# The first and the last group of a routed expert layer: where weight parts are made, when the next weights are fetched, and in what pieces rows are turned, split and finished

### What does this kernel compute?

```python
h = layernorm(x) * (1 + scale) + shift;  x = x + gate * attention(h)       # block 0, 16 heads of 16, masked
h = layernorm(x) * (1 + scale) + shift;  x = x + gate * gelu_mlp(h)
h = layernorm(x) * g + b + shift         # block 1, 16 heads of 64, q and k normalised
x = x + attention(h) @ Wout.T
tok  = x.reshape(8192, 256)
gate = softmax(tok @ Wgate.T)                          # 8 experts
vals, idx = top_k(gate.T, 1024)                        # every expert picks its 1024 tokens
g = layernorm(tok[idx]) * mlp_g + mlp_b
y = gelu(g @ fc1s[e].T + b1s[e]) @ fc2s[e].T + b2s[e]  # 256 -> 1024 -> 256
tok = tok.at[idx].add(y * vals)
```

### What was edited?

- The seventh round of each stage of the search tries two candidates and no longer four, by a last digit of three values.
- ScalarE makes the high parts of the first expert's first-layer weights in the fifth and sixth rounds, and VectorE their low parts in quarters, one in each of the last eight rounds. The low parts of the second layer's weights are made when all eight gathers of the first expert are issued.
- The fetch of the second expert's first weights waits until the first expert's gathers have landed.
- The moments of the first group wait for each gathered tile by itself; its rows are turned tile by tile, and split in two halves. The root of the second group goes ahead of the next gathers.
- In the last group, chunks of the second layer are put off: chunk 0 of all four tiles follows `up` 4, chunk 1 follows `up` 7, and then each tile goes through chunks 2 to 7 in one piece and is weighted and added to the output by itself. Further buffers hold the later chunks' gelu.

```diff
+LAST_RADIX = 3
...
-        b = unit * RADIX ** (STAGE - 1 - j % STAGE)
-        c[:, C_TRY + RADIX * j:C_TRY + RADIX * (j + 1)] = b, 2 * b, 0.5 * unit - 3 * b, 0.5 * unit - 4 * b, 0
+        ends = j % STAGE == STAGE - 1
+        b = unit * (1 if ends else LAST_RADIX * RADIX ** (STAGE - 2 - j % STAGE))
+        c[:, C_TRY + RADIX * j:C_TRY + RADIX * (j + 1)] = (
+            b, 2 * b, 0.5 * unit - (2 if ends else 3) * b, 0.5 * unit - 4 * b, 0)
...
+        def tries(i):
+            return 1 if i % STAGE == STAGE - 1 else 2
+
+        def tries_until(i):
+            return 2 * (i + 1) - (i + 1) // STAGE
...
-                for c in range(2):
+                for c in range(tries(i)):
                     nc.scalar.activation(junk_a[:, c, :], x[:, :], ACT.Sign, bias=tried(i)[:, 2 + c:3 + c],
                                          accum_out=cnt[:, 2 + c:3 + c]).then_inc(s["count_a"], 1)
-                if i < len(parts):
-                    table_part(*parts[i])
-            for n in range(4):
+                if 4 <= i < 6:
+                    experts.weights_ahead(act, i - 4)
+                else:
+                    table_part(*parts[i if i < 4 else i - 2])
+            for n in range(2, 4):
                 experts.weights_ahead(act, n)
             ls.own_numbers(act, 0)
...
@@ -1744,7 +1755,8 @@
-                        bass.IndirectOffsetOnAxis(g.rows[:, 0, c:c + 1], 0)).then_inc(g.gathered[h], 16)
+                        bass.IndirectOffsetOnAxis(g.rows[:, 0, c:c + 1], 0)).then_inc(g.gathered0[k] if h == 0 else g.gathered1, 16)
+                pool.sem_inc(s["issued"], 1)
...
-                for c in range(2):
...
+                if i >= 6:
+                    experts.low_quarter_ahead(dve, i - 6)
                 dve.wait_ge(s["counted"], i + 1)
-                nc.vector.scalar_tensor_tensor(flags[:, :], b_n[:, 0:RADIX - 1], 1.0,
-                                               cst[:, C_FULL:C_FULL + RADIX - 1], ALU.mult, ALU.is_ge,
+                width, full = 2 * tries(i), C_FULL + 2 - tries(i)
+                nc.vector.scalar_tensor_tensor(flags[:, 0:width], b_n[:, 0:width], 1.0,
+                                               cst[:, full:full + width], ALU.mult, ALU.is_ge,
                                                accum_out=dig[:, :]).then_inc(s["digit"], 1)
                 dve.wait_ge(s["digit"], i + 1)
                 dve.wait_ge(s["base"], i + 1)
...
-            for n in range(4):
-                experts.lows_ahead(dve, n)
+            dve.wait_ge(s["issued"], 1)
+            for n in range(2):
+                experts.low_w2(dve, 0, n)
             experts.moments_ahead(dve)
...
-                pe.wait_ge(s["count"], 2 * (i + 1))
-                pe.wait_ge(s["count_a"], 2 * (i + 1))
+                pe.wait_ge(s["count"], tries_until(i))
+                pe.wait_ge(s["count_a"], tries_until(i))
                 if i:
                     pe.wait_ge(s["digit"], i)
-                nc.tensor.matmul(b_n[:, 0:RADIX - 1], same[:, :], cnt[:, :], start=True, stop=True)\
+                counts = cnt[:, :].rearrange("p (a c) -> p a c", a=2)[:, :, 0:tries(i)]
+                nc.tensor.matmul(b_n[:, 0:2 * tries(i)], same[:, :], counts, start=True, stop=True)\
...
+        LAST = NI - 1
+
+        def spare(w, n):
+            return w[:, :, :].rearrange("p c m -> p (c m)")[:, 80 + n * GTOK:80 + (n + 1) * GTOK]
+        late_hi = [h_hi[:, 0, n, :] for n in range(DC)] + [spare(w1_hi[0], n) for n in range(DC)]
+        late_lo = [h_lo[:, 0, n, :] for n in range(DC)] + [spare(w1_lo[0], n) for n in range(DC)]
+        y_last = [b_y[LAST % 2][0], b_x[0], b_y[LAST % 2][1], b_x[1]]
+
+        def high_of(i, n):
+            return late_hi[n - RING] if i == LAST and n >= RING else u_hi[:, n % RING, :]
+
+        def low_of(i, n):
+            return late_lo[n - RING] if i == LAST and n >= RING else u_lo[:, n % RING, :]
...
-            if i < 2:
-                dve.wait_ge(g.gathered[i], 16 * GT)
-            else:
+            if i == 1:
+                dve.wait_ge(g.gathered1, 16 * GT)
+            elif i > 1:
                 dve.wait_ge(s[f"gather{i % 4}"], 16 * GT * (i // 4 + (i % 4 >= 2)))
             for k in range(GT):
+                if i == 0:
+                    dve.wait_ge(g.gathered0[k], 16)
                 nc.vector.bn_stats(st[:, k, :], xg[i % 4][:, k, 0:D]).then_inc(s["stats"], 1)
...
-        def lows_ahead(dve, n):
-            (low_w1 if n < 2 else low_w2)(dve, 0, n % 2)
+        def low_quarter_ahead(dve, q):
+            kc, cols = q // 4, slice(q % 4 * (MLP // 4), (q % 4 + 1) * (MLP // 4))
+            dve.wait_ge(s["w1_hi"], kc + 1)
+            last = nc.vector.tensor_tensor(w1_lo[0][:, kc, cols], w1[:, kc, cols], w1_hi[0][:, kc, cols].bitcast(F32),
+                                           ALU.subtract)
+            if q % 4 == 3:
+                last.then_inc(s["w1_lo"], 1)
...
+                if e == 1:
+                    sp.wait_ge(g.gathered1, 16 * GT)
                 sp.dma_start(w1[:, :, :], a["fc1s"][e]).then_inc(s["w1_in"], 16)
                 sp.wait_ge(s["w2_hi"], 2 * e)
...
-                        if at >= RING:
+                        if at >= RING and not (i == LAST and n >= RING):
                             act.wait_ge(s["y"], at - RING + 1)
-                        nc.scalar.copy(u_hi[:, n % RING, :], uf[:, n % RING, :]).then_inc(s["u_hi"], 1)
+                        nc.scalar.copy(high_of(i, n), uf[:, n % RING, :]).then_inc(s["u_hi"], 1)
...
             root(0)
+            root(1)
             gather(2)
-            root(1)
...
+            def weigh_last(k):
+                i = LAST
+                if k == 0:
+                    dve.wait_ge(s[f"added{i % HALF}"], 16 * GT * (i // HALF))
+                dve.wait_ge(s["ys"], GT * i + max(k - 1, 0))
+                dve.wait_ge(s["y_tile"], k + 1)
+                nc.vector.tensor_tensor(tmp[:, k % 2, :], y_last[k][:, 0:D], b2[:, E - 1, :], ALU.add)\
+                    .then_inc(s["y1"], 1)
+                dve.wait_ge(s["y1"], 2 * i + k + 1)
+                nc.vector.tensor_scalar(ys[i % HALF][:, k, :], tmp[:, k % 2, :], wt[i % 4][:, k:k + 1], None, ALU.mult)\
+                    .then_inc(s["ys"], 1)
+
+            for c in range(DC):
+                dve.wait_ge(s["hT"], c + 1)
+                high = nc.vector.tensor_copy(h_hi[:, 0, c, :], hT[:, c, :]).then_inc(s["h_part"], 1)
+                dve.wait_ge(s["h_part"], c + 1)
+                low = nc.vector.tensor_tensor(h_lo[:, 0, c, :], hT[:, c, :], h_hi[:, 0, c, :].bitcast(F32),
+                                              ALU.subtract)
+            low.then_inc(s["h_lo"], 1)
+            dve.sem_inc(s["h_hi"], 1)
             rows(dve, 1, b_x[1])
...
+                        nc.vector.tensor_tensor(low_of(i, n), uf[:, n % RING, :],
+                                                high_of(i, n).bitcast(F32), ALU.subtract)\
                             .then_inc(s["u_lo"], 1)
-                    if i >= 1 and n in (2, 3):
+                    if i == NI and n < GT:
+                        weigh_last(n)
+                    elif i >= 1 and n in (2, 3):
                         weigh(i - 1, n - 2)
...
+            def transpose_first():
+                for k in range(GT):
+                    pe.wait_ge(s["xhat"], k + 1)
+                    for c in range(DC):
+                        last = nc.tensor.transpose(b_x[c][:, k * P:(k + 1) * P],
+                                                   xhat[:, k, c * P:(c + 1) * P], ident)
+                last.then_inc(s["xT"], 1)
+
...
+            def down_last(k, first, end):
+                toks, p = slice(k * P, (k + 1) * P), (E - 1) % 2
+                for n in range(first, end):
+                    pe.wait_ge(s["u_hi"], MC * LAST + n + 1)
+                    pe.wait_ge(s["u_lo"], MC * LAST + n + 1)
+                    last = split_sum(nc.tensor, y_last[k][:, 0:D], high_of(LAST, n)[:, toks], low_of(LAST, n)[:, toks],
+                                     w2_hi[p][:, n, :], w2_lo[p][:, n, :], n == 0, n == MC - 1)
+                if end == MC:
+                    last.then_inc(s["y_tile"], 1)
...
                         if n == 1 and (has(0) if h == 0 else has(1)):
-                            transpose_x(i + 1)
+                            if has(0):
+                                transpose_x(i + 1)
                             if not has(0):
+                                transpose_first()
                                 pe.wait_ge(s["hT"], DC)
                                 ls.count_in(pe, 1, b_x[0])
                                 ls.number(pe, 1, b_x[1])
-                        if n >= LAG:
+                        if n >= LAG and h == 1 and not has(1):
+                            if has(0) and n == 4:
+                                pe.wait_ge(s["y1"], 2 * (i - 1))
+                                pe.wait_ge(s["hT"], DC * NI)
```

(48 more changed lines are left out.)

### What does the profiler show before the change?

How to read it: one execution, slowest core, us unless ns; L and a number is a source line. 1 busy time by engine, 2 the same in 40 slices (tenths; PEclk the granted TensorE clock), 3 DMA queues, 4 the chain that set the end, 5 groups by cost and what they waited for, 6 DMA issues and landing times. The chain is left out here.

```text
span 2410.6 us, 67217 instructions
## 1 busy us (share of the span) xinstructions
PE 2286.6 (95%) x24944; PEld 2025.2 (84%) x24944; DVE 1981.8 (82%) x3837; ACT 1473.5 (61%) x2919; POOL 1025.3 (43%) x939
## 2 busy tenths in 40 slices
PE   7999999999999899999999999999999826999997
PEld 6888888899999788888888888888888715999996
DVE  8999999767676799999999999999999776777763
ACT  6999998766666455555555555555555453666553
POOL 5888887300000144343434343434344204454544
PEclk9999999999999999999999999999999857999998
DMA  4111110111011000000000000000000022343423
GB/s 147 44 39 44 39 44 23 49 32 33 22 33 32 28 15 18 13 17 13 17 13 17 14 16 17 13 17 13 17 13 17 15 62 94 77 96 81 101 49 35
DMA packets 78721, 89.23 MB, mean 37 GB/s; under 512 B 18480, under 2 KB 72496, under 8 KB 76080
## 3 DMA queue, kind: packets, MB, share of 16 engines
q1 hardware_dynamic: 66352, 71.10, 9.5%
q0 software_dynamic: 12288, 17.05, 4.2%
HBM read 62.42 MB, written 25.69 MB: 37 GB/s over the span
## 5 line engine op out<-in xcount | busy, mean ns | idle before, releaser
L1286 POOL TENSOR_TENSOR a_rq<-a_vq,minus_half 128x8 f32<-128x8 f32 x256 | 417.5, 1640 | 97.9 <-DVE a_vq L1310 97.9
L1229 ACT ACTIVATE a_sq<-a_bqk 128x512 f32<-128x512 f32 x256 | 152.8, 597 | 404.5 <-PE a_bqk L129 402.0
L1281 POOL TENSOR_TENSOR a_rstd<-a_veps,minus_half 128x1 f32<-128x1 f32 x63 | 34.7, 551 | 564.3 <-DVE a_veps L1357 564.3
L127 PE MATMUL a_bqk<-wqk_hi,a_h_lo 128*128 128x512 f32 x512 | 207.4, 405 | 3.3 <-DVE a_h_lo L1326 3.3
L129 PE MATMUL a_bqk<-wqk_hi,a_h_hi 128*128 128x512 f32 x512 | 201.0, 393 | 0.0
L128 PE MATMUL a_bqk<-wqk_lo,a_h_hi 128*128 128x512 f32 x512 | 200.7, 392 | 0.0
L1302 DVE TENSOR_TENSOR a_qk<-a_bqk,a_rq 128x512 f32<-128x512 f32 x256 | 176.1, 688 | 29.6 <-POOL a_rq L1286 29.5
L2032 ACT ACTIVATE e_u<-e_bu,e_b 128x512 f32<-128x512 f32 x128 | 88.1, 688 | 149.3 <-PE e_bu L129 148.2
L2156 DVE TENSOR_TENSOR e_u_lo<-e_u,e_u_hi 128x512 fp32r<-128x512 f32 x128 | 88.5, 692 | 109.2 <-ACT e_u_hi L2037 108.6
L1294 DVE TENSOR_REDUCE a_ss<-a_sq 128x8 f32<-128x512 f32 x256 | 173.8, 679 | 2.7 <-ACT a_sq L1229 1.0
L127 PE MATMUL a_bb<-w_parts,a_o_lo 128*128 128x256 f32 x512 | 161.1, 315 | 0.5 <-DVE a_o_lo L1400 0.5
(11 more groups left out here) (342 smaller groups left out, 7988.4 us busy)
## 6 DMA issues: line engine op xcount, KB each, us to landing
a_qk<-gates_of_rows SPq DMA_DIRECT2D x32, 256.0 KB, 4.3
tokens<-a_xs SPq DMA_DIRECT2D x64, 128.0 KB, 1.7
out<-a_xs SPq DMA_DIRECT2D x64, 128.0 KB, 1.7
e_w<-in_fc1s SPq DMA_DIRECT2D x8, 1024.0 KB, 5.5
e_w<-in_fc2s SPq DMA_DIRECT2D x8, 1024.0 KB, 4.8
a_gate<-gates_of_rows SPq DMA_DIRECT2D x122, 64.0 KB, 2.5
X<-in_x SPq DMA_DIRECT2D x56, 128.0 KB, 2.1
wst<-in_qkv_w SPq DMA_DIRECT2D x16, 128.0 KB, 2.5
```

What stands on the lines that cost most here:

```text
L127: tensor.matmul(to, w_lo, x_hi, start=start, stop=False)
L1229: nc.scalar.activation(sq[:, n * BK:(n + 1) * BK], b_qk[:, n * BK:(n + 1) * BK], ACT.Square).then_inc(s["sq"], 1)
L1286: nc.gpsimd.tensor_tensor(rq[:, 8 * n:8 * n + 8], vq[:, 8 * n:8 * n + 8], g.mhalf[:, 0:8], ALU.pow).then_inc(s["rq"], 1)
```

### How long did it take before?

| what | value |
|---|---|
| time, median of 3 runs | 2413.2 us (2411.42 to 2415.25) |
| profiled execution | 2412.34 us, its span 2410.6 us |
| busy share of the span, TensorE (PE) | 95% |
| busy share of the span, VectorE (DVE) | 82% |
| busy share of the span, ScalarE (ACT) | 61% |
| busy share of the span, GpSimd (POOL) | 43% |
| TensorE busy from 1976 to 2012 us | 7.35 of 36 us, granted clock 0.50 |
| TensorE busy from 2012 to 2024 us | 8.47 of 12 us, granted clock 0.64 |
| TensorE busy from 2327 to 2390 us | all of it, granted clock 1.00 |

### What happened to the run time?

Run time went down by 0.64%.

The changed kernel takes 2397.64 us (median of four runs, 2397.02 to 2400.17) against 2413.86 us for the kernel before (median of four, 2411.42 to 2415.25): 16.2 us less, a ratio of 0.9936 with a 95% interval of 0.9919 to 0.9953. The profiled execution took 2398.07 us with a span of 2396.3 us.

The account below looks back on a forecast made before the run. The prediction saw no single engine saturated in the changed stretches: the path hops between engines and TensorE waits. Its terms, 1.45 - 0.4 + 1.3 + 4.7 + 5.5 = 12.5 us saved, gave 2401 us, range 2397.5 to 2404.5.

Parts of the forecast that it names:

- One term of the forecast: First expert's gathers: low weight parts start only after all eight are issued, so the moments begin some 0.4 us later.
- the other four: Gains forecast for search 1.45 us, first split 1.3, second half 4.7 and last group's scatters 5.5.
- the gathers: Rows land earlier, but low parts wait for all eight issues, near 2000 us; moments begin some 0.4 us later.
- the second group: Before the second transposes: root ahead removes TensorE's 3.20 us wait and keeps the clock up; 4.7 us gained.
- the end: Last group finished tile by tile: three scatters hide under TensorE, the last starts about 2395.1; 5.5 us gained.
- The rival: Last group's first layer, no longer interleaved, starves TensorE; with overrun search gaps and the 3.20 us wait, about 2415 us; slower 0.02.
- The two shorter rounds of the search: In the search: two rounds each lose one Sign pass of about 0.73 us; 1.45 us off the path.
- The weight parts: Moved into search rounds, they should fit the idle ends, about 0.6 us on VectorE and 1.1 on ScalarE.
- The first transposes and the split: First group: transposes run row tile by row tile and conversion overlaps, with VectorE's list work still ahead; 1.3 us gained.

### Why the forecast of a gain held, and which step was wrong

The kernel was forecast faster, 2401 us in a range of 2397.5 to 2404.5. It took 2397.64 us, at the lower edge, and that the median lies inside the range is in part luck: two of its four executions (2397.02 and 2397.20) lie below it. One term of the forecast was off by 3.8 us; the other four were put at 12.95 us together and gave 12.27. The gain comes mainly from three places where the engines waited for one another in the first and the last group, the gathers (3.38 us), the second group (4.80) and the end (5.06). Only 1.25 us come from work left out, in the search. TensorE's busy time over the whole span is 2285.2 us after and 2286.6 before.

**The main cause, nearly 10 us in two pieces, is that work of GpSimd no longer stands in TensorE's way or behind it.** In the second group the root of the variances (their reciprocal square root, which normalising needs) now goes ahead of the gathers of the third. TensorE's wait before the second transposes went from 3.20 to 0.27 us. As TensorE no longer paused, its granted clock stayed at 2.4 GHz, and the transposes took 1.06 us instead of 1.94. That was forecast at 4.7 us and measured 4.80. The near agreement is in part luck: the forecast's three parts, 3.20 for the wait, 1.07 for the transposes and 0.75 for the products behind them, add up to 5.02 and not to 4.7. They gave 2.93, 0.88 and 0.58, and another 0.41 came ahead of the wait, where the products went from 0.63 to 0.43 us each sooner, 3.55 us behind the first one instead of 4.40. With the root alone put back behind the gathers, the kernel took 2404.62 us, TensorE waited 3.97 us, and the stretch was 5.5 us longer.

At the end, the four scatters, one for each tile of 128 tokens, used to start behind TensorE's last product; now three start ahead of it. The last one starts 1.71 us behind TensorE's end instead of 6.77. That was forecast at 5.5 us and measured 5.06. The forecast had the last scatter start at about 2395.1, some 1.2 us behind TensorE's end of 2393.94; in the changed kernel VectorE is done with the last tile 0.91 us behind that end, and GpSimd starts another 0.80 us later. With the old end alone put back the kernel took 2402.54 us, and the last scatter again came 6.80 us behind TensorE. The rival, that the first layer without the second's products between would starve TensorE, did not come about: 369.22 us from the first product of the second layer to the last, 369.26 before.

**The step that was wrong is the gathers.** The forecast said that the low parts of the second layer's weights (what is left of a weight beside its rounded copy) "now start only when all eight gathers are issued", near 2000 us, so that the moments would "begin some 0.4 us later than before". In fact the first normalised row came 3.38 us earlier, counted from the writing of the first expert's list of tokens. Two things were misread. The signal stands in the loop over halves and so comes behind four gathers, not eight. And it did not wait even for these four: VectorE started the low parts at 1991.17, when GpSimd had ended one gather and three of the four were still to be done. So the low parts lay under the gathers, and the statistics of each tile could start as it landed. Where a small memset of GpSimd behind all eight gathers gave the signal, the low parts waited as the forecast had it: the first normalised row came 3.95 us later than in the changed kernel, 0.57 us later than before the change, and the time was 2402.45 us. The arithmetic of the step was right for a kernel that this one was not. That run changed both the count and the kind of the signal. By its rows the fourth gather ended 6.2 us behind the list and the eighth 11.3. The low parts take 2.36 us and the moments up to the root's input 2.1, so by an estimate from these rows a signal that waited for four finished gathers would have hidden the low parts as well, if only just. No run tests it.

The Trainium skill's "Advanced Engine Details and Errata", section "Sequencer Loop", has the sequencer push engine instructions into a queue and read on. The early signal agrees: it rose when one of the four gathers ahead of it had ended.

**What made those 3.4 us.** The forecast said that the rows would land earlier, but gave it no worth. With the next weights' fetch let back in among the gathers, the fourth tile was used 5.7 us after its issue ended instead of 1.9, and the normalised rows came 2.04 us later. So some 2 us of the 3.4 are the fetch, taken out of the gathers' way. The other 1.3 us no run isolates, but the rows divide them. With the fetch back, the statistics of the fourth tile started 12.9 us behind the list, where those of all four tiles had started at 13.3, with one gather issue stretched to 1.92 us beside the low parts where there had been two, of 1.93 and 1.95. And then only one tile's statistics were left to take, 0.43 us instead of 1.40. The Trainium skill's "DMA: Bandwidth & Descriptors", section "Issuing engines are not separate DMA queues", says that DMAs which ScalarE, SyncE or GpSimd start run on the same 16 DMA engines and interleave. The 5.7 against 1.9 us agree.

What limits this stretch now is GpSimd. The first group's root had its input at 1998.80 and started at 2001.06, when the four gathers of the second group had been issued: the order that was mended for the second group still costs the first one a wait of 2.26 us.

**The terms that were about right.** The two shorter rounds of the search were put at 1.45 us, and the search became 1.25 us shorter; in one round VectorE stood idle for 0.30 us before it chose the candidates, for no reason that the trace shows. The weight parts fitted the gaps of the search, as forecast: rounds that hold a high part are still 2.62 us (1949.64 to 1952.26). The first transposes and the split were put at 1.3 us and gave 1.16. As forecast, the list work of VectorE, now 2.27 us in the chain, kept them from giving more. These three are read from the two traces; no run puts them back alone.

What stays open is a few tenths to some us of the total: the medians differ by 16.2 us, the stretches named here by 15.5, and the untouched part ahead of them varied by 1.19 us between the two profiled executions.

### What carries over to other kernels?

Where a slow issuer such as GpSimd has both transfers to issue and a small step that others wait for, put the small step first, and see what the end of a pause gives back beyond its length: the clock here added 1.5 us (0.88 and 0.58) to a wait of 2.9. A signal that is put behind queued work of an engine is no proof that this work has ended; if the order matters, let an instruction of the engine itself carry the signal, and if the early signal turns out well, know that it is early. Read the indentation of a signal as carefully as its count.

### What did the runs show of the hardware?

- A semaphore increment in GpSimd's program behind four gathers was seen by VectorE at 1991.17, when the first gather had just ended (1989.73 + 1.27 = 1991.00); the increment of a memset behind eight came when the last had ended (1999.14), and VectorE started at 1999.46.
- An indirect gather's issue took 0.95 to 0.97 us with VectorE idle and 1.92 us while VectorE's low parts ran. GpSimd's root took 1.04 us with VectorE idle and 1.41 us beside VectorE's list work.
- Two megabytes fetched beside the gathers put the use of the fourth tile from 1.9 to 5.7 us behind its issue, though the issues kept their pace of 1.26 us.
